# A graph attention layer on one core: signs and compares of the first two slabs between the blocks of x

**Profiler page.** The page is one execution under the profiler, slowest core; times in us unless marked ns, Lnnn a source line. Parts: engine busy times, 40 slices in busy tenths (PEclk is TensorE's granted clock), DMA queues, the critical chain, the costliest instruction groups (busy, mean ns, idle before and its releaser), DMA issues.

```text
span 1000.1 us, 24012 instructions
## 1 busy us (share of the span) xinstructions
PE 965.9 (97%) x9098; PEld 850.9 (85%) x9098; DVE 924.6 (92%) x2379; ACT 887.9 (89%) x1038; POOL 202.4 (20%) x210
## 2 busy tenths in 40 slices
PE   7899779999999999999999999999999999999996
PEld 7798779988888888888888888888888888888885
DVE  5999888799999999999999999999998989999996
ACT  5899999799998999989998998999998988999861
POOL 0244021021311212021221302131131203112131
PEclk9999989999999999999999999999999999999998
DMA  9787799999999999999999999999999999999910
GB/s 293 274 318 245 260 330 342 281 340 323 297 304 301 345 328 326 318 290 351 333 320 317 328 309 327 348 310 321 334 307 319 322 302 311 331 346 321 320 31 27
DMA packets 226341, 301.34 MB, mean 301 GB/s; under 512 B 70256, under 2 KB 95024, under 8 KB 226096
## 3 DMA queue, kind: packets, MB, share of 16 engines
q10 hardware_dynamic: 142992, 251.49, 80.5%
q1 hardware_dynamic: 83232, 48.29, 18.2%
HBM read 280.82 MB, written 4.23 MB: 285 GB/s over the span
## 4 chain that ended last, share of the span: by engine, by line
PE 64%; DMA 12%; DVE 11%; ACT 7%; issue 3%; ACTq 2%; POOL 0%; DVEq 0%; SPq 0%; POOLq 0%
PE acc L1118 30%; PE psT L1121 28%; DMA slabs<-in_adj_dram 11%; ACT mask L494 3%; PE acc L1124 3%; DVE x_sign L768 3%; ACT x_sign L538 3%; ACTq L322 2%; PE acc L1059 1%; DVE shared L781 1%; DVE shared L789 1%; DVE values L719 1%; PE psT L1049 1%; DVE scratch L781 1%; DVE shared L759 0%
## 5 line engine op out<-in xcount | busy, mean ns | idle before, releaser
L1118 PE MATMUL acc<-values,shared 128*128 128x258 f16 x3840 | 858.7, 272 | 4.7 <-DVE scratch L803 2.7
L1121 PE MATMUL psT<-values,shared 128*128 128x258 f16 x3584 | 797.7, 273 | 0.0
L494 ACT ACTIVATE mask<-slabs 128x2048 uint8<-128x2048 int32 x256 | 487.3, 1905 | 53.0 <-DMA slabs<-in_adj_dram 29.4
L1118 PEld LDWEIGHTS acc<-values,shared 128*128 128x128 fp8e4 x3840 | 376.7, 98 | 56.9 <-issue 4.3
L1121 PEld LDWEIGHTS psT<-values,shared 128*128 128x128 fp8e4 x3584 | 343.3, 96 | 52.7
L538 ACT ACTIVATE x_sign<-s_row,steep_t 128x512 uint8<-128x512 f32 x512 | 338.8, 711 | 6.6 <-DVE shared L781 5.3
L768 DVE TENSOR_SCALAR x_sign<-s_row,neg_t 128x512 uint8<-128x512 f32 x512 | 248.9, 527 | 0.0
L789 DVE SCALAR_TENSOR_TENSOR shared<-shared 128x256 int32<-128x256 int32 x448 | 205.8, 500 | 0.0
L781 DVE SCALAR_TENSOR_TENSOR shared<-shared,x_sign 128x256 int32<-128x256 int32 x448 | 186.2, 456 | 4.8 <-issue 2.1
L421 POOL TENSOR_TENSOR scratch<-mean_wh,empty 128x512 f32<-128x512 f32 x15 | 18.4, 1229 | 391.7 <-DVE rden L819 391.7
L762 DVE SCALAR_TENSOR_TENSOR shared<-mask,shared 128x256 int32<-128x256 int32 x118 | 66.8, 566 | 4.1
(11 more groups left out here) (121 smaller groups left out, 536.4 us busy)
## 6 DMA issues: line engine op xcount, KB each, us to landing
slabs<-in_adj_dram ACTq DMA_DIRECT2D x464, 512.0 KB, 8.8
slabs<-in_adj_dram SPq DMA_DIRECT2D x48, 512.0 KB, 5.6
values<-in_x_dram SPq DMA_DIRECT2D x16, 256.0 KB, 5.6
scratch<-in_x_dram ACTq DMA_DIRECT2D x16, 256.0 KB, 8.2
s_row<-s_line SPq DMA_DIRECT2D x1, 3840.0 KB, 11.9
out_dram<-scratch ACTq DMA_DIRECT2D x15, 256.0 KB, 11.3
shared<-shared SPq DMA_TRANSPOSE x112, 8.5
out_dram<-scratch SPq DMA_DIRECT2D x4, 64.0 KB, 1.5
```

What stands on the lines that cost most here:

```text
L494: nc.scalar.activation(mask[n % MB], slab[n % RING], ACT.Sign).then_inc(mask_ready, 1)
L1118: ins = mm(acc[r][:, 0:2 * C1], pos[:, at:at + P], values_of[:, 0:2, :], start=start, stop=stop and apart, skip_group_check=True)
L1121: return mm(neg_acc[r][:, 0:2 * C1], neg[:, at:at + P], values_of[:, 2:4, :], start=start, stop=stop, skip_group_check=True)
```

**Old kernel.**

- time, median of 3 runs: 1005.62 us (1000.68 to 1005.74)
- the profiled execution's own time: 1001.91 us
- its span: 1000.1 us
- PE busy: 965.9 us (97%)
- DVE busy: 924.6 us (92%)
- ACT busy: 887.9 us (89%)
- POOL busy: 202.4 us (20%)
- chain of waits, largest shares: PE 64%, DMA 12%, DVE 11%, ACT 7%
- one sign of a slab, L494: 1905 ns, x256

**Reference program.**

```python
Wh = x @ W
a1, a2 = a[:128, 0], a[128:, 0]
e = (Wh @ a1)[:, None] + (Wh @ a2)[None, :]
e = jnp.where(e > 0, e, 0.2 * e)
e = jnp.where(adj > 0, e, -9e15)
h = jax.nn.elu(softmax(e, axis=1) @ Wh)
out = layernorm(x + h)
```

**Modification.** The signs of slabs 0 and 1 are taken in halves by ScalarE between blocks of x, and VectorE does the compares of slabs 0 and 1 and the first packing there too. ScalarE's signs run one slab further ahead of the products. The row factors (z08, zmin, zmax, and ScalarE's alpha and beta) come behind the first slab. TensorE makes ten transposes before the first data, and turns the first block of x before it waits for W. The fp32 products of quarters 14 and 15 get rooms of their own: quarter 14 both, quarter 15 one of two.

```diff
+    WARM = 10
+    EARLY = 2
         def prods(m):
-            return [v_words[:, (m + 2) * QW + k * SC * C1:(m + 2) * QW + (k + 1) * SC * C1]
-                    .rearrange("p (c w) -> p c w", w=C1) for k in range(2)]
+            room = (v_words[:, (m + 2) * QW:(m + 3) * QW] if m + 2 < VQ else
+                    x_turned[:, :] if m + 2 == VQ else rest_words[:, :]
+                    ).rearrange("p (k c w) -> p k c w", c=SC, w=C1)
+            return [room[:, k] for k in range(room.shape[1])]
-        WIDE_Q = range(1, VQ - 2)
+        WIDE_Q = range(1, VQ)
...
         def _(act):
+            def half_sign(n, q):
+
+                if q == 0:
+                    act.wait_ge(slab_landed[n], 32)
+                ins = nc.scalar.activation(mask[n][:, q], slab[n][:, q], ACT.Sign)
+                if q == 1:
+                    ins.then_inc(mask_ready, 1)
...
                 keep_wh(g - 1)
+                if g == 9:
+                    half_sign(0, 0)
+                if g == 11:
+                    half_sign(0, 1)
+                if g == 13:
+                    half_sign(1, 0)
             keep_wh(NG - 1)
+            half_sign(1, 1)
...
-            normalize(0)
+            normalize(2)
             act.wait_ge(bias_ready, 2)
...
-            normalize(1)
...
+            compare(0, 0, 0)
...
                     if first and m:
                         high_values(m)
-                    elif first:
+                    if first and m == 3:
                         factors()
...
-                    compare(g, m, g * SLABS + m)
+                    if not first or m:
+                        compare(g, m, g * SLABS + m)
                     n = g * SLABS + m
-                    for i in range(up_to(n - 1, NORM_LEAD, NORM_RAMP), up_to(n, NORM_LEAD, NORM_RAMP)):
+                    for i in range(up_to(n - 1, NORM_LEAD, NORM_RAMP, AHEAD + 1), up_to(n, NORM_LEAD, NORM_RAMP, AHEAD + 1)):
...
         def _(dve):
             for g in range(NG):
                 keep_wh(g)
                 largest_wh(g)
+                if g == 3:
+                    dve.wait_ge(wh_dve, 2)
+                    dve.wait_ge(wh_act, 2)
+                    link(nc.vector.tensor_scalar(neg_t[:, 0:EARLY * SC], wh[:, 0:EARLY * SC, D], -1.0, None, ALU.mult))
+                if g == 8:
+                    dve.wait_ge(srow_copied, 1)
+                    compare(0, 0, 0)
+                if g == 11:
+                    compare(0, SC, 1)
+                if g == 13:
+                    pack(0)
...
-                    if not first:
+                    if not first or m == 0:
                         split(g, n)
-                    if m + 1 < SLABS:
+                    if first and m == 0:
+                        rest(g, n)
+                        row_factors()
+                    if first and m == 0:
+                        pass
+                    elif m + 1 < SLABS:
                         compare(g, (m + 1) * SC, m + 1)
...
-            for m in range(AHEAD):
-                pack(m)
-            compare(0, 0, 0)
+            pack(1)
             low_values(0)
...
         def _(pe):
-            pe.wait_ge(w_in_landed, 32)
+            pe.wait_ge(consts_ready, 1)
+            for _ in range(WARM):
+                nc.tensor.transpose(psT[3][:, 0:P], ident[:, :], ident[:, :])
             pe.wait_ge(consts_ready, 3)
...
+            turn_x(0)
+            pe.wait_ge(w_in_landed, 16)
             nc.tensor.transpose(p_wh[0][0][:, 0:D], w_in[:, 0:D], ident[:, :]).then_inc(wt_ready, 1)
-            turn_x(0)
+            pe.wait_ge(a_in_landed, 16)
             pe.wait_ge(wt_copied, 1)
```

More of the change, by code:

```diff
@@ L103, in gat_kernel @@
         leaky = s_row
+        x_turned = sb("x_turned", [P, 2 * SC * C1], F32)
+        rest_words = sb("rest_part", [P, RB * C1], F32)
+        rest_part = rest_words[:, :].rearrange("p (r w) -> p r w", w=C1)
+        assert SC == RB and 2 * SC * C1 >= 2 * GROUP
         def prods(m):
-            return [v_words[:, (m + 2) * QW + k * SC * C1:(m + 2) * QW + (k + 1) * SC * C1]
-                    .rearrange("p (c w) -> p c w", w=C1) for k in range(2)]
+            room = (v_words[:, (m + 2) * QW:(m + 3) * QW] if m + 2 < VQ else
+                    x_turned[:, :] if m + 2 == VQ else rest_words[:, :]
+                    ).rearrange("p (k c w) -> p k c w", c=SC, w=C1)
+            return [room[:, k] for k in range(room.shape[1])]
         spare = sb("spare", [P, 1], F32)
@@ L126, in gat_kernel @@
         above_words = [x_sign[:, :].bitcast(I32)[:, k * W4:(k + 1) * W4] for k in range(IB)]
-        x_t = [sb(f"x_t{k}", [P, GROUP], F32) for k in range(2)]
+        x_t = [x_turned[:, k * GROUP:(k + 1) * GROUP] for k in range(2)]
         q1 = sb("q1", [P, NC], F32)
@@ L161, in gat_kernel @@
             wide[:, k * GROUP:(k + 1) * GROUP].rearrange("p (r d) -> p r d", d=D) for k in range(6))
-        rest_part = sb("rest_part", [P, RB, C1], F32)
         empty = sb("empty", [P, RB], F32)
@@ L219, in split_block, with up_to @@
             return g >= FIRST_SPLIT and r < SPLIT_BLOCKS
-        def up_to(n, lead, ramp):
-            return min(NG * SLABS, n + 1 + min(lead, AHEAD + max(0, n - ramp)))
+        def up_to(n, lead, ramp, base=AHEAD):
+            return min(NG * SLABS, n + 1 + min(lead, base + max(0, n - ramp)))
         acc = [ps(f"acc{r}", [P, 512], F32) for r in range(RB)]
@@ L235, in gat_kernel @@
         w_in_landed = sem("w_in_landed")
+        a_in_landed = sem("a_in_landed")
         x_landed = [sem(f"x_landed{k}") for k in range(NG)]
@@ L264, in gat_kernel @@
         z_ready = sem("z_ready")
+        z_step = sem("z_step")
         q_ready = sem("q_ready")
@@ L356, in _ @@
                     sp.wait_ge(slab_landed[k], 32)
-                sp.wait_ge(mask_ready, AHEAD)
+                sp.wait_ge(mask_ready, AHEAD + 1)
                 sp.dma_start(adj_row, adj_rows[:, 0, :]).then_inc(row_landed, 16)
@@ L461, in _ @@
             act.dma_start(a_in[:, :], a.rearrange("(k p) o -> p (k o)", p=P),
-                          allow_slow_non_contiguous=True).then_inc(w_in_landed, 16)
+                          allow_slow_non_contiguous=True).then_inc(a_in_landed, 16)
             def turn_x(g):
@@ L505, in _ @@
             nc.scalar.activation(q2[:, :], neg_t[:, :], ACT.Exp, bias=stat[:, T_NEG_LEAK], scale=-LEAK).then_inc(q_ready, 1)
-            normalize(1)
-            def factors():
-                act.wait_ge(z_ready, 2)
-                nc.scalar.activation(alpha[:, :], zmin[:, :], ACT.Exp).then_inc(q_ready, 1)
-                nc.scalar.activation(beta[:, :], zmax[:, :], ACT.Exp, scale=-1.0).then_inc(q_ready, 1)
[L514 to L528, removed]
-            act.wait_ge(xt_ready, NG)
-            high_values(0)
             def compare(g, m, n):
@@ L544, in _, with factors, high_values @@
             act.wait_ge(steep_ready, 1)
+            compare(0, 0, 0)
+            def factors():
+                act.wait_ge(z_ready, 2)
+                nc.scalar.activation(alpha[:, :], zmin[:, :], ACT.Exp).then_inc(q_ready, 1)
+                nc.scalar.activation(beta[:, :], zmax[:, :], ACT.Exp, scale=-1.0).then_inc(q_ready, 1)
+            def high_values(m):
+                if m == 0:
+                    act.wait_ge(qs_ready, 4)
+                if m - 2 in WIDE_Q:
+                    act.wait_ge(low_parts, m - 1)
+                for k, q in enumerate((q1, q2)):
+                    if m in WIDE_Q and k < len(prods(m)):
+                        act.wait_ge(prod_ready, 2 * (m - WIDE_Q[0]) + k + 1)
+                        ins = nc.scalar.copy(V[:, m * SC:(m + 1) * SC, 2 * k, :], prods(m)[k])
+                    else:
+                        for c in range(m * SC, (m + 1) * SC):
+                            ins = nc.scalar.activation(V[:, c, 2 * k, :], wh[:, c, 0:C1], ACT.Copy, scale=q[:, c:c + 1])
+                    ins.then_inc(high_act, 1)
+            act.wait_ge(xt_ready, NG)
+            high_values(0)
             def evacuate(g):
@@ L668, in _ @@
             nc.vector.tensor_copy(w_in[:, D + 1:CW], p_srow[:, 0:1]).then_inc(wt_copied, 1)
-            def keep_wh(g):
-                dve.wait_ge(wh_ready, g + 1)
-                half = p_wh[g % 2][0].rearrange("p (c w) -> p c w", w=CW)
-                nc.vector.tensor_copy(wh[:, g * RB:g * RB + 2, :], half).then_inc(wh_dve, 1)
-            def largest_wh(g):
-                dve.wait_ge(wh_dve, g + 1)
-                dve.wait_ge(wh_act, g + 1)
-                nc.vector.tensor_reduce(gmax[:, g:g + 1], wh[:, g * RB:(g + 1) * RB, 0:D], AX.XY, ALU.max,
-                                        apply_absolute_value=True).then_inc(gmax_ready, 1)
@@ L683, in _ @@
[L683 to L686, removed]
-            nc.vector.tensor_reduce(stat[:, 2:3], wh[:, :, D], AX.X, ALU.min, negate=True).then_inc(pmax_in, 1)
-            dve.wait_ge(gmax_ready, NG)
```

(105 more changed lines are left out.)

**Forecast.** ScalarE was taken to bound the kernel from 100 to 150 us and TensorE from about 150 us on. Gains of 2 + 1.9 + 1.9 = 5.8 us took 1005.6 to 999.8 us, range 993 to 1004.5 us.

**Outcome.** Slower: a run takes 0.55% more time than it did.

| | before | after |
|---|---|---|
| time, median of 12 runs each | 1002.81 us (1000.68 to 1005.74) | 1008.30 us (1004.24 to 1019.17) |
| ratio | | 1.0055, 95% interval 1.0032 to 1.0079 |
| the profiled execution's own time | 1001.91 us | 1008.68 us |
| its span | 1000.1 us | 1006.9 us |
| PE busy | 965.9 us | 969.9 us |

The account below looks back on a forecast made before the run.

Parts of the forecast that it names:

- The step that failed: From about 150 us TensorE, busy 299.55 of 300 us between 200 and 500 us, sets the pace; only reaching it earlier wins.
- 3 us forecast for the first product: At the start, sign of slab 1, row factors, compare and packing leave the path; first product about 3 us earlier.
- The 1 us charged for the four half signs between the blocks of x: In the stage of x, four half signs, 3.8 us, mostly fit ScalarE's gaps; 1 us charged, leaving net 2 us.
- That keeping TensorE turning at the start wins nothing: At the start, keeping TensorE turning was to gain nothing, as its clock there is full already.
- The 1.9 us for a sign done ahead: One sign more done before ScalarE becomes the limit was to save 1.9 us.
- the 1.9 us for wide values: In quarters 14 and 15, wide copies instead of eight small ones, 2.44 us per quarter, were to save ScalarE 1.9 us.
- The strongest way to the other side: Sign stops ScalarE in the stage of x until its slab lands; stage grows some 8 us, about 1008 us; slower: 0.07.

**Why the prediction was wrong.**

**The step that failed** is the first: from about 150 us on TensorE sets the pace, so the change can only win by letting it get there earlier. The forecast took the later stretch to be of one length, whatever came before it. It was not. In the profiled execution the changed kernel was 1.7 us ahead at slab 24, where the forecast had added up 5.8 us, 1.9 us ahead at slab 92, and 6.9 us behind at slab 228: 8.8 us lost where the list of instructions is the same in both kernels. The sum was also counted from 1005.6 us, the median of three runs; over twelve the kernel before took 1002.81 us.

**The main cause of the measured outcome** is in that stretch: at the turns of the groups TensorE waits for sums that ScalarE takes out late, as ScalarE comes late through its fixed order of signs and compares, and transfers that have not landed hold it up there. TensorE's waits for these sums grew from 2.7 to 7.9 us; the longest (2.98 us) came after a sign had stood 1.79 us for its slab, and it also cost 3.4 us at the lower clock. It was shown by taking away the load: with half of each slab's bytes left out both kernels lost these waits, TensorE was busy 400.00 of 400 us, the way from slab 92 to slab 228 took 484.0 us in both (487.5 before and 496.3 changed with all bytes), and they took 996.77 (before) and 996.36 us (changed). That it is slabs alone was not shown: ScalarE's waits for slabs were 28.5 us before and 27.6 changed, no longer in sum, while VectorE waited 4.7 us for pairs turned by a transfer, which before it never did; half the bytes took both away. A busy share of 299.55 in 300 us hid how little room there is: in the kernel before, too, ScalarE had stood 44 times for a slab.

**What in the change brings the longer waits** is settled only in part. Without the rooms for wide values the changed kernel took 1.0073 of the time before, so they are not what brings them. Two other parts remain. One is the early signs and compares, with signs a slab further ahead: the changed kernel without any of TensorE's part took 1.0030 of before (1.0010 to 1.0051), with a start 1.9 us later than before (group 2 at 191.6 us) and 5.5 us of TensorE's waits at the turns. The other is the ten transposes: ten of them put into the kernel before at a place where TensorE idles left the start as it was and cost 0.31% (0.09 to 0.53%). But the changed kernel without its ten still took 1.0041 of before (1.0024 to 1.0057), so their share in the change is not shown. What ten idle transposes move is the place of TensorE's later instructions. The trace lists instruction transfers of 16 KB, one for each four slabs; they fell at 1.86 of the four in the kernel before, at 1.65 in the changed one, at 1.67 with the idle ten, at 1.89 in the changed one without its ten (means worked out from the times of transfers and products). That these transfers delay others wasn't tried by itself, and the last of these kernels, with the place of before, still lost 0.41%.

**The start: 3 us forecast for the first product, 4.1 us found, and worth little.** Without the ten transposes it came at 42.83 us, only 1.5 us earlier than before. The forecast did not follow ScalarE to slab 4. Its load is issued when the kernel has chosen its path, at about 36 us, and it landed at 48.6 us. In the kernel before, ScalarE got there just then and waited 0.95 us; with signs a slab further ahead it got there at 40.6 and waited 8.04 us. What was gained at slab 0 was gone at slab 3 (61.9 against 60.2 us).

**The 1 us charged for the four half signs between the blocks of x was about right**: with TensorE's part alone the stage of x ended at 28.57 us, in the changed kernel at 29.78. The half signs took 1.06 us each.

**That keeping TensorE turning at the start wins nothing was wrong**, though not in each execution. The granted clock of 1.00 for the first 10 us was read as full speed. The durations say otherwise: in the kernel before, eight products of x took 1.94 us at 7.37 and 1.06 at 12.22 us; behind ten transposes they took 1.15 us at 6.73. The first two rows are of the kernel before, the third of the changed one, and the last of the changed one without the rooms for wide values, which has the ten too:

```profile
7.37 1.94 PE L1059 MATMUL acc<-w_in,x_t 128*128 128x130 f32 x8
...
12.22 1.06 PE L1059 MATMUL acc<-w_in,x_t 128*128 128x130 f32 x8
```

```profile
6.73 1.15 PE L1102 MATMUL acc<-w_in,x_turned 128*128 128x130 f32 x8
```

```profile
7.27 1.94 PE L1096 MATMUL acc<-w_in,x_t 128*128 128x130 f32 x8
```

The Trainium skill, "TensorE: Matmul & The Clock Gate", section "Part 1: The HAM clock gate", says that the slow state is the default and activity releases it; these durations agree. The changed kernel without the ten ended the stage of x at 32.37 us instead of 29.78, and the 2.6 us stayed to slab 24 (161.3 against 158.4). But the last row shows that the ten don't win this each time: the products were slow there until 11.5 us, and the stage of x ended at 32.27 us. Of four profiled executions with the ten at the start two had fast products by 6.8 us and two only behind 9.3 and 11.5 us; of six without them the products turned fast between 8.8 and 11.8 us. A lead of 1.7 us at slab 24, read from one execution of each kernel, is no larger than this spread.

**The 1.9 us for a sign done ahead and the 1.9 us for wide values** did not reach the end. ScalarE's copies did shrink, from 2.44 us to 1.24 us for quarter 14 (0.61 + 0.63) and to 1.90 us for quarter 15 (0.63 + 1.27), and ScalarE was busy 27.86 instead of 29.55 us between 120 and 150 us. The rooms alone in the kernel before made 1.0019 of its time (0.9994 to 1.0044): no gain that can be seen.

**The strongest way to the other side**, that a sign in the stage of x would stand for its slab with TensorE behind it, named the right time (1008 us) by another mechanism, and so by luck. Signs in the stage of x did not stand for their slabs: slab 1 had landed at 24.5 us and its sign began at 25.4. ScalarE did stand for a slab, with TensorE behind it, but at slab 4 and near the turns of the groups.

**What to carry to other kernels.**

Where TensorE is busy nearly all of a long stretch, also ask how late its next input may be before it stands; if a load, the engine that takes it up and TensorE run at almost one rate, time won ahead of the stretch need not arrive behind it. Halving the load's bytes in both versions is a quick test of whether the difference lies in an engine or in the supply; it relieves all other transfers too, so it does not say which of them was late. Work that is moved ahead in a fixed order also moves ahead the wait for the load behind it: follow the order to the first load that cannot come earlier.

**What the runs showed of the hardware.**

- Ten transposes on an idle TensorE near 40 us, which moved neither the first product nor group 2 by more than 0.2 us, made the kernel slower by 0.31% (0.09 to 0.53%) in the medians; the trace of its profiled execution (1001.45 us) does not show how.
- Between 200 and 900 us whole slabs landed 9.6 us (median) after the issue of their second transfer in the kernel before, half slabs 3.8 us. Pairs turned by transfers that SyncE issues, unchanged in their bytes, landed after 8.5 and 4.4 us, and ScalarE's loads of x rows after 8.2 and 2.9 us. The Trainium skill, "DMA: Bandwidth & Descriptors", section "Issuing engines are not separate DMA queues", says that transfers of all issuers run on the same 16 engines and interleave; that one issuer's transfers land sooner when another's bytes are halved agrees.
- The granted clock of a stretch can read 1.00 while products take nearly twice their later time: 1.94 us for eight of them at 7.37 us against 1.06 us for eight at 12.22 us, in the kernel before.
- When the products at the start turned fast differed from one execution to the next, by 2.2 us where all work and transfers up to then are the same: the slow products of x ended at 8.8 us in the kernel before with half the bytes (which leaves out bytes from slab 4 on only) and at 11.0 us in the kernel before.
